# A token, recurrence and expert chain on one core: the order of all calls, and the experts in three loops out of step

### Which function is being tuned?

```
h = tok(x)                    # patches, layernorm @ W1, layernorm, @ Wp1, layernorm, silu, @ Wp2
h = concat([h, txt], axis=1)
h = h + attn(layernorm(h))    # the recurrence
h = h + ffn(layernorm(h))     # the experts

# attn, per token t: S is the state
sa = S @ (-kk_t)
S = S * decay_t + outer(sa, kk_t * a_t) + outer(v_t, k_t)
o_t = S @ r_t                 # then a norm of o, a gate and W_o

# ffn
gate_logits = x @ Wg + bg + bias
topk_vals, topk_idx = top_k(gate_logits, 2);  topk_w = softmax(topk_vals)
combine = sum(one_hot(topk_idx) * topk_w)
h = relu(einsum('td,edh->teh', x, W1) + b1)
y = einsum('teh,ehd->ted', h, W2) + b2
out = einsum('ted,te->td', y, combine)
```

### What does the change do?

It has three parts.

The list of calls in `run` is put into another order nearly from end to end. In the opening, image(1) and image(2) now stand ahead of lora(0, 0), image(3) ahead of cum(0, 0), and turn(0, 0) behind proj(0, 1). GpSimd's W1l comes ahead of the second normalising factor. In the rounds, cum, out, apply, hats and fuse change places with the levels of the inversion by a call or two. Before the experts, stats(0), att(0) and some steps move forward, and out(2, 1) and fuse(2, 1) stand ahead of weights(0, 0).

The experts' calls are cut into pairs: front(u, p) and back(u, p) with p from 0 to 3. Within a front call PE makes z of expert a, the gate broadcast of expert a - 1, z of a + 1, the broadcast of a. A new call tail() makes the last broadcast and the last gate product. The back calls stand one to three pairs behind their front calls.

There are four relu buffers in place of two; the new ones lie in FAB[1], which the rounds no longer need by then. ACT's relu of expert x waits for the gate product of x - 4 in place of x - 2.

The core of the diff:

```diff
-        RL = [xT0[:, i, 0:HALF * P] for i in range(2)]
+        RL = [xT0[:, i, 0:HALF * P] for i in range(2)] + [
+            t[:, :, :].rearrange("p w t -> p (w t)")[:, 0:HALF * P] for t in FAB[1]]
...
             image(0)
             proj(0, 0)
-            lora(0, 0)
             factors()
-            cum(0, 0)
             image(1)
             image(2)
+            lora(0, 0)
+            image(3)
+            cum(0, 0)
             blank()
+            image(4)
             hats(0, 0)
             gates(0, 0)
-            image(3)
-            image(4)
+            image(5)
             products(0, 0)
-            image(5)
             keep(0, 0)
+            proj(0, 1)
             turn(0, 0)
-            proj(0, 1)
             apply(0, 0)
...
-            out(2, 1)
             heads(1)
             rank(0)
             att(1)
             choose(0)
+            out(2, 1)
+            fuse(2, 1)
             parts(0)
+            weights(0, 0)
             split(1)
             rest(1)
-            weights(0, 0)
-            fuse(2, 1)
+            front(0, 0)
             feat(1, 0)
+            front(0, 1)
             feat(1, 1)
-            front(0, 0)
+            front(0, 2)
...
# ACT
-                    if x >= 2:
-                        act.wait_ge(hc_done, x - 1)
-                    nc.scalar.activation(RL[x % 2][:, :], PS[:, Z_BANK[x % 2], 0:HALF * P], ACT.Relu,
+                    if x >= len(RL):
+                        act.wait_ge(hc_done, x - len(RL) + 1)
+                    nc.scalar.activation(RL[x % len(RL)], PS[:, Z_BANK[x % 2], 0:HALF * P], ACT.Relu,
...
# DVE
+            def front(u, p):
+                a = E * u + 2 * p
+                if a:
+                    gated(a - 1)
+                gated(a)
+
+            def tail():
+                gated(NX - 1)
...
# PE
+            def front(u, p):
+                a = E * u + 2 * p
+                hidden(a)
+                if a:
+                    spread(a - 1)
+                hidden(a + 1)
+                spread(a)
```

More of the change, by code:

```diff
@@ L402, in run @@
             tlt(0, 0, 0)
+            cum(0, 1)
             lt(0, 1, 0)
-            cum(0, 1)
             tlt(0, 1, 0)
@@ L410, in run @@
             products(0, 1)
+            keep(0, 1)
             tlt(0, 2, 0)
-            keep(0, 1)
+            lt(0, 3, 0)
             lora(1, 0)
-            lt(0, 3, 0)
             turn(0, 1)
-            apply(0, 1)
-            lt(0, 0, 1)
             tlt(0, 3, 0)
             cum(1, 0)
+            lt(0, 0, 1)
+            out(0, 0)
+            apply(0, 1)
+            hats(1, 0)
+            fuse(0, 0)
             tlt(0, 0, 1)
-            out(0, 0)
-            hats(1, 0)
             lt(0, 1, 1)
-            fuse(0, 0)
-            tlt(0, 1, 1)
-            lt(0, 2, 1)
+            gates(1, 0)
             products(1, 0)
             keep(1, 0)
-            gates(1, 0)
+            tlt(0, 1, 1)
+            proj(1, 1)
+            lt(0, 2, 1)
+            apply(1, 0)
             tlt(0, 2, 1)
-            proj(1, 1)
+            turn(1, 0)
             lt(0, 3, 1)
-            turn(1, 0)
-            apply(1, 0)
+            lora(1, 1)
             tlt(0, 3, 1)
             lt(1, 0, 0)
-            lora(1, 1)
+            out(0, 1)
             tlt(1, 0, 0)
-            out(0, 1)
             cum(1, 1)
@@ L456, in run @@
             out(1, 0)
+            gates(1, 1)
             cum(2, 0)
@@ L548, in run @@
             read(6)
[L549 removed]
+            front(1, 2)
             step(7)
+            front(1, 3)
             read(7)
             read(8)
+            stats(2)
             back(1, 0)
[L554 removed]
+            front(2, 0)
             centre(2)
[L556 removed]
             back(1, 1)
+            front(2, 1)
+            back(1, 2)
             heads(2)
+            front(2, 2)
+            att(2)
+            back(1, 3)
+            front(2, 3)
             fold(1)
[L560 to L561 removed]
+            back(2, 0)
             split(2)
+            back(2, 1)
+            back(2, 2)
             rest(2)
[L564 to L565 removed]
+            front(3, 0)
             feat(2, 0)
[L567 removed]
+            front(3, 1)
             feat(2, 1)
[L569 removed]
+            front(3, 2)
             rank(2)
[L571 removed]
             choose(2)
+            back(2, 3)
+            front(3, 3)
             parts(2)
             fold(2)
+            back(3, 0)
             back(3, 1)
+            back(3, 2)
             weights(2, 0)
[L577 to L584 removed]
+            front(4, 0)
+            front(4, 1)
+            back(3, 3)
+            front(4, 2)
+            weights(2, 1)
+            front(4, 3)
+            back(4, 0)
+            back(4, 1)
+            front(5, 0)
+            back(4, 2)
+            front(5, 1)
+            fold(3)
+            front(5, 2)
+            back(4, 3)
+            front(5, 3)
             fold(4)
+            tail()
             back(5, 0)
             back(5, 1)
+            back(5, 2)
+            back(5, 3)
             fold(5)
@@ L1286, in _ @@
                 stats=stats, centre=centre, heads=heads, att=att, split=split, rest=rest, rank=rank, choose=choose,
-                parts=parts, front=front, fold=fold)
+                parts=parts, front=front, fold=fold, tail=tail)
         @block.tensor
@@ L1576, in gates_of, with hidden @@
                 return CT[u // 2 % 2][:, u % 2 * HALF * P:(u % 2 + 1) * HALF * P]
-            def front(u, h):
-                if u == 0 and h == 0:
+            def hidden(x):
+                u, e = divmod(x, E)
+                if x == 0:
                     pe.wait_ge(hoc_ready, NU)
@@ L1607, in back, with front, tail @@
-            def back(u, h):
-                if h == 0:
+                if x >= 2:
+                    pe.wait_ge(hc_done, x - 1)
+                mm(PS[:, C_BANK[x % 2], 0:HALF * P], PK[:, e * P:(e + 1) * P], gates_of(u),
+                   start=True, stop=True).then_inc(c_ready, 1)
+            def front(u, p):
+                a = E * u + 2 * p
[4 more added lines that the diff above has]
+                spread(a)
+            def tail():
+                spread(NX - 1)
@@ L1610, in back @@
+            def back(u, p):
+                if p == 0:
                     if u == 0:
@@ L1633, in _ @@
                 turn=turn, apply=apply, lt=lt, tlt=tlt, out=out, fuse=fuse, step=step, read=read, heads=heads, att=att,
-                feat=feat, rank=rank, weights=weights, front=front, back=back, fold=fold)
+                feat=feat, rank=rank, weights=weights, front=front, back=back, fold=fold, tail=tail)
 def kernel(**inputs):
```

155 lines of the change are left out of this document (66 added, 89 removed).

### What did one profiled run look like?

How to read it: one execution, slowest core, us unless ns; L and a number is a source line. 1 busy time by engine, 2 the same in 40 slices (tenths; PEclk the granted TensorE clock), 3 DMA queues, 4 the chain that set the end, 5 groups by cost and what they waited for, 6 DMA issues and landing times.

```text
span 240.5 us, 3785 instructions
## 1 busy us (share of the span) xinstructions
PE 195.8 (81%) x1259; PEld 143.1 (60%) x1259; DVE 146.8 (61%) x529; ACT 87.6 (36%) x221; POOL 73.9 (31%) x123
## 2 busy tenths in 40 slices
PE   0477436498999999999989996719989799998995
PEld 0464323357776786867968775616748465656662
DVE  2981864715765736856747848683846758585550
ACT  2012400225435353544433223304455043736640
POOL 2805658123534365643542343221000112000000
PEclk9975555559999999999999999955999799999999
DMA  7900000000000000000000000000000000001000
GB/s 214 325 1 0 0 0 0 0 3 0 3 3 0 1 3 0 0 3 0 3 0 1 3 0 0 3 1 0 0 1 19 0 0 20 0 0 35 0 0 33
DMA packets 2354, 4.06 MB, mean 17 GB/s; under 512 B 400, under 2 KB 1552, under 8 KB 2336
## 3 DMA queue, kind: packets, MB, share of 16 engines
q1 hardware_dynamic: 1728, 3.05, 3.8%
q10 hardware_dynamic: 608, 0.77, 1.1%
HBM read 3.24 MB, written 0.59 MB: 16 GB/s over the span
## 4 chain that ended last, share of the span: by engine, by line
PE 63%; DVE 20%; issue 6%; POOL 4%; ACT 4%; DMA 2%; DVEq 0%; POOLq 0%
PE PS L1598 5%; PE PS L1295 5%; PE PS L1617 5%; PE PS L1441 4%; PE PS L1604 4%; PE PS L1599 3%; PE PS L1457 3%; PE PS L1453 3%; PE PS L1362 3%; PE PS L1407 3%; PE PS L1429 2%; PE PS L1508 2%; PE PS L1366 2%; DVE P L939 2%; PE PS L1486 2%
## 5 line engine op out<-in xcount | busy, mean ns | idle before, releaser
L903 ACT ACTIVATE xT<-PS,CL 128x384 f32<-128x384 f32 x48 | 25.4, 579 | 18.0 <-PE PS L1599 16.6
L1598 PE MATMUL PS<-XHL,W1h 128*128 128x384 f32 x48 | 20.4, 425 | 0.0
L1275 DVE TENSOR_TENSOR HC<-xT,PS 128x384 f32<-128x384 f32 x24 | 12.2, 552 | 11.7 <-ACT xT L903 7.0
L1132 DVE TENSOR_TENSOR YI<-PS,KC 128x256 f32<-128x256 f32 x24 | 10.1, 420 | 13.7 <-PE PS L1441 13.1
L748 POOL TENSOR_SCALAR ve<-mv 128x6 f32<-128x6 f32 x6 | 1.6, 262 | 53.6 <-DVE mv L1181 53.6
L1599 PE MATMUL PS<-XHL,W1l 128*128 128x384 f32 x48 | 16.7, 348 | 0.0
L1441 PE MATMUL PS<-PI,AT 128*128 128x128 f32 x96 | 16.0, 289 | 0.1
L1457 PE MATMUL PS<-QT,YI 128*128 128x128 f32 x96 | 15.0, 279 | 0.0
L1604 PE MATMUL PS<-CT,PK 128*128 128x384 f32 x48 | 14.2, 370 | 0.6 <-DVE EX L1275 0.5
L1598 PEld LDWEIGHTS PS<-XHL,W1h 128*128 128x128 f32 x48 | 9.7, 202 | 7.6 <-ACT xT L903 4.9
L1441 PEld LDWEIGHTS PS<-PI,AT 128*128 128x128 f32 x96 | 12.6, 191 | 2.3 <-issue 1.1
(11 more groups left out here) (214 smaller groups left out, 479.5 us busy)
## 6 DMA issues: line engine op xcount, KB each, us to landing
KC<-in_consts SPq DMA_DIRECT2D x1, 706.0 KB, 6.4
out_h<-H SPq DMA_DIRECT2D x6, 96.0 KB, 1.6
ARCH<-in_w SPq DMA_DIRECT2D x1, 512.0 KB, 9.4
AW<-in_attw SPq DMA_DIRECT2D x1, 484.0 KB, 8.2
PT<-in_patches SPq DMA_DIRECT2D x1, 384.0 KB, 4.0
RW<-in_rows ACTq DMA_DIRECT2D x1, 296.0 KB, 6.8
W<-in_w SPq DMA_DIRECT2D x1, 256.0 KB, 9.3
HT<-in_text ACTq DMA_DIRECT2D x1, 192.0 KB, 4.2
```

The costliest lines, as they stand in the source:

```text
L903: nc.scalar.activation(RL[x % 2][:, :], PS[:, Z_BANK[x % 2], 0:HALF * P], ACT.Relu, bias=CL[:, COLS["b1e"]][:, e:e + 1]).then_inc(relu_don ...
L1132: TT(YI[s][:, :, :], pairs(bank(s, 2)[:, 0:G * P]), twice(const(f"m{LEVELS[li]}")), ALU.mult)\
L1275: TT(HC[e], RL[x % 2][:, :], PS[:, C_BANK[x % 2], 0:HALF * P], ALU.mult)\
L1598: mm(z, W1h[:, e * EH:(e + 1) * EH], xhl, start=True, stop=False)
```

### How long did it take before?

| what | us |
|---|---|
| median of three runs | 240.05 (239.99 to 241.11) |
| the profiled execution | 242.28 |
| its span, first to last instruction | 240.5 |
| PE busy | 195.8 (81%) |
| DVE busy | 146.8 (61%) |
| ACT busy | 87.6 (36%) |
| GpSimd busy | 73.9 (31%) |

### Faster or slower?

New time over old: 0.9204, so faster.

The changed kernel takes 221.41 us (median of four runs, 220.01 to 222.80) against 240.56 in the same session: 0.9204 of the time, 95% interval 0.912 to 0.9288. That is 19.2 us less. I had forecast 11.8 less (228.2, range 220.5 to 235.0). The profiled execution took 222.68 us, with a span of 220.9.

The account below looks back on a forecast made before the run. It took a chain through all engines to bound the opening, PE the rounds, waits the hand-over, and PE with hidden waits the experts. Gains 8.3 + 0 + 1.0 + 2.5 = 11.8 us gave 228.2 us, range 220.5 to 235.

Parts of the forecast that it names:

- Opening: Start to lt(0, 0, 0): earlier first normalise shortens the chain, lt(0, 0, 0) at 46.0; 8.3 us won, bounds 5 and 9.5.
- the 5.9 us of the earlier trace rows: Opening: full clock returns 5.9 us after PE's unbroken run begins, so at 42.8 us after the change.
- The page rule: Opening: VectorE and GpSimd share a port lock; second normalise could lose some 0.7 us beside RN and RR, left out.
- Rounds: Chunk rounds, 54.3 to 124.7 us: PE itself the limit, as many new bare waits as old; 0, bounds -2 and +2.
- Hand-over: Chunk rounds to first expert product: fuse(2, 1) moves into PE's wait for the gates; 1.0 us won, bounds -1.5 and +3.5.
- Upstream ... I price that as a draw: Hand-over: stats(0) and att(0) move forward, but DVE additions now stand ahead of split(0) and read(5)'s; no net gain.
- feat's share: Hand-over: the feat pair, moved between the first expert calls, saves nothing because its time comes back later.
- Experts: From 166.5 us: 6.0 won from waits for ACT and DVE, 3.5 lost; net 2.5 us, bounds -1 and +5.5.
- The 1 us for DVE running close behind: Experts: DVE's gate products and some 15 us of routing follow close behind PE; charged as 1 us lost.
- slower: the clock falls in the expert loops: Rival, experts: new loops' waits keep PE at 1.2 GHz; 20 such us would give 248; chance 0.09.
- nothing is won: Rival: the opening's 8.3 us come back as a longer wait in the hand-over; 240 us, chance 0.04.
- more is won: Rival: loops hide all relu waits and the hand-over finds gates ready; 18 us won, 222 us, chance 0.17.

Follow-up runs that it names:

- open_only: Kernel before with only the changed kernel's call list up to lt(0, 0, 0), the first inversion product: 231.81 us, 0.9643 of before.
- old_middle: Changed kernel with before's whole order between lt(0, 0, 0) and choose(0), other parts as changed: 223.17 us, 0.928 of before.
- experts_only: Kernel before with the changed kernel's expert calls from front(0, 0) on, feat pair still ahead of them: 235.13 us, 0.9794 of before.
- two_relu: Changed kernel with two relu buffers in place of four: 223.16 us, 0.9284 of before.
- in_phase: Changed kernel with before's order inside a pair: both z, then both gate broadcasts, nothing in tail(): 221.98 us, 0.9234 of before.
- w2_by_four: Changed kernel with back calls put together in twos, so W2 comes in 11 groups in place of 15: 225.83 us, 0.941 of before.
- fill_both: Changed kernel plus unused identity products in PE's idle places of opening and hand-over, resized after earlier filling runs: 216.10 us, 0.9033 of before.
- fill_hand: Changed kernel plus unused identity products in two of PE's idle places of the hand-over, 5 and 8: 220.46 us, 0.9195 of before.

### Why was the prediction right, and where its sizes were wrong?

**Opening: right, by its steps.** Everything came 0.87 us later than in the profile of before, because proj(0, 0) itself started at 17.27 in place of 16.40. With this taken off: first normalise at 20.1 (forecast 20.2), second normalise 27.4 (27.35), XHD transposes 36.8 (36.9), proj(0, 1) 39.85 (40.1). The clock was back at least 1.1 us sooner than worked out: by 42.54 in the trace, so by 41.7, where I had 42.8 from the 5.9 us of the earlier trace rows. That lt(0, 0, 0) came at 46.10, 0.1 from the forecast, is thus luck in part: two errors cancel, the later start and the sooner clock. open_only shows that the 8 us are kept whole.

The page rule that I had set beside it, from "SBUF — State Buffer", section "SBUF: two separate sides" of the Trainium skill, held for W1l both times (3.11 and 2.92 beside it, 0.98 to 1.08 without, and one scaling that ends with W1l), and not for RN: that operation took 0.74 from 28.54 on, beside the second normalise of 0.98, which lost nothing. A span on GpSimd is rough, so how much of the 0.74 it held a port no row shows. So the 0.7 us by that rule were rightly left out.

**Rounds: right.** 70.65 against 70.4, and 70.52 with the old order (old_middle).

**Hand-over: the mechanism was right, two terms too small.** The step that failed first is "Upstream ... I price that as a draw". I counted what new additions stand ahead on DVE, and did not follow the chain from the steps over read(5) and heads(1) to the gates on PE: att(0) and a level of the inversion no longer stand between step(4) and read(5), and the rank products moved from 30.1 to 27.6 behind lt(2, 1, 0). Worth 2.2 to 2.4 us (old_middle). The second is feat's share, which I let come back whole; the pair costs 1.0 between the experts in place of 2.0 ahead of them. Fuse's 1.6 and its addition's 0.6 (measured 0.5) were as forecast. 2.3 + 1.6 - 0.5 + 1.0 = 4.4 us of the 6.1 in the first table. Another 1.0 is only moved, since feat's pair stands in the experts' stretch now; the last 0.7 I cannot give to a row. One sign did not come: PE waits 2.05 us for the gates, not 4 to 6, since out(2, 1) and fuse(2, 1) lie in the wait and the distance from the rank products to CP stayed; my own sum had fuse there.

**Experts: the gain was larger, and one of the charges never came.** I had 6.0 won and 3.5 lost. Won: the waits at loads fell by 4.6 for ACT, 1.6 for DVE at the broadcasts, and about 1.0 for DVE at W2, 7.2 in all. Lost: five more W2 groups at 0.34, 1.7 (forecast 1.5). The 1 us of low clock came: 2.3 us more at half speed in experts_only than in open_only, so about 1.2. The 1 us for DVE running close behind did not, and there the sum had the sign wrong: PE's idle time in X fell from 4.17 us in open_only to 2.78 in experts_only, 1.4 won. 7.2 - 1.7 - 1.2 + 1.4 = 5.7, beside the 5.66 between the two. I had also said that the waits go because other work stands between the front calls, not by the buffers or the order within a pair: two_relu gives the buffers 1.3 to 1.6 of it, in_phase the order 1.1 to 1.5. The places of the calls are worth more than either, as w2_by_four shows (5.3 longer).

**A clock drop that I had not counted.** In the profile of before, W2 behind the last two reads ran at half speed:

```profile
189.43 2.77 PE L1617 MATMUL PS<-HC,W 128*64 128x384 f32 x8
```

Eight rows in 2.77, where full speed is 1.51. open_only has the old experts and the same two waits there (0.67 and 0.56 us, against 0.68 and 0.56), but no drop, and its X is 1.33 shorter than that of before: of the difference between the two profiles, about that much belongs to the one execution, not to the change.

The rival "slower: the clock falls in the expert loops" is refuted, and so is "nothing is won". What came was the rival "more is won" in size (222), though not by its parts: the relu waits went, but the gates were not ready; the wait of 2.05 was left.

Not settled: why proj(0, 0) starts up to 1.5 us later in one execution than in another, and when the low clock ends in the opening.

### What carries over to other kernels?

Where a hand-written order is changed, follow the longest chain through each engine's new order, call by call, before pricing the small additions that moved: here the reads came 3.6 us sooner because other calls no longer stood between them and the steps, which was worth more than every charge beside it. Take the waits that a reordering removes from the weight loads, by releaser. Before two profiles are compared, compare how long each ran at the low clock in that stretch: here it hid what the order within a pair is worth. In-order engines need cover under each wait for another engine; which work lies there matters more than how many changes of kind it makes, and small products without use, sized to the gap, held the clock here where no useful work fitted.

### What did the runs show of the hardware that I had not expected?

- A profile's record of the granted clock can be missing: the page of the changed kernel shows 9 through an opening whose rows took double time (four rows of proj in 2.02 us at 17.27, against 1.12 in fill_both). Durations of rows with known full-speed values settle it.
- Products without use gained some 4 us here (0.9204 to 0.9033 of before), with the groups resized to end before the wait that they fill. Where the clock had fallen ahead of them (fill_hand) they took 3.73 us, overran, and cost the 1.6 us in H that the faster start of the experts gave back.
- A DVE scaling of 0.25 us that meets GpSimd's W1l stands until W1l is over (2.25 and 2.45 us), so four scalings take 2.92 and 3.11 against 0.98 to 1.08; an addition and the variances beside W1l keep their length in the changed kernel, and a GpSimd operation on two columns of 0.74 us does not slow the scalings.
- The first projection starts at 15.93 to 17.47 us in the fourteen profiles, which share the calls ahead of it but for the added products of two and one pair of calls; the four whole times of the changed kernel lie 2.8 us apart. That the one makes most of the other is not shown.
